# Wide weighted sums: block numbers loaded one step later; one-head rows added by identity product

## What was changed

In the four-head sums VectorE now does the first add of a group and the one-hots of the group after next, and only then loads eight block numbers: those of the other three adds of this group and of the next group's four and the first of the group after. The waits for each add stay. In the attention stage TensorE adds the gathered rows itself, by four products with the identity matrix into the same PSUM bank, and waits for the rows; ScalarE copies the bank to SBUF, and VectorE begins with the leaky ReLU.

```diff
+    def mark(self, ins):
+        ins.then_inc(self.s.h, 1)
+        self.k += 1
+
+    def all_done(self):
+        n = self.s.at(self.k)
+        self.eng.wait_ge(self.s.h, n if self.j is None else self.j * self.per + n)
...
+                    def add(r, u, b):
+                        o = table[:, bass.ds(b * both, both)]
+                        return V.tensor_tensor(o, o, spot(r, u), ALU.add)
+
+                    def first_add(n, r, b):
+                        dve.wait_ge(products_made.h, products_made.done(n))
+                        c.mark(add(r, 0, b))
+                        hots(n + 2, (r + 2) % RING)
+
+                    def other_adds(r, bs):
+                        c.all_done()
+                        for u in range(1, GROUP):
+                            c.mark(add(r, u, bs[u - 1]))
+                            c.all_done()
+                        dve.sem_inc(added.h, 1)
+
+                    def trip(j, last=False):
+                        for r in range(0, RING, 2):
+                            bs = numbers_at(dve, brow, j * per_trip + (r * GROUP + LEAD + 1), 2 * GROUP, BLOCKS)
+                            other_adds(r, bs[0:3])
+                            first_add(j * RING + (r + 1), r + 1, bs[3])
+                            other_adds(r + 1, bs[4:7])
+                            if not (last and r == RING - 2):
+                                first_add(j * RING + (r + 2), (r + 2) % RING, bs[7])
+
                     for r in range(2):
                         hots(r, r)
-                    with dve.Fori(0, trips) as j:
+                    first_add(0, 0, numbers_at(dve, brow, LEAD, GROUP, BLOCKS)[0])
+                    with dve.Fori(0, trips - 1) as j:
                         c.open(j, per_trip)
-                        for r in range(RING):
-                            n = j * RING + r
-                            if r % 2 == 0:
-                                bs = numbers_at(dve, brow, j * per_trip + (r * GROUP + LEAD), 2 * GROUP, BLOCKS)
-                            dve.wait_ge(products_made.h, products_made.done(n))
-                            for u in range(GROUP):
-                                o = tables[u % len(tables)][:, bass.ds(bs[r % 2 * GROUP + u] * both, both)]
-                                add = V.tensor_tensor(o, o, spot(r, u), ALU.add)
-                                if u == 0:
-                                    hots(n + 2, (r + 2) % RING)
-                                c.link(add, running=len(tables) - 1 if u < GROUP - 1 else 0)
-                            dve.sem_inc(added.h, 1)
-                    c.close(trips)
-                    if one:
-                        c.link(V.tensor_tensor(tables[0], tables[0], tables[1], ALU.add))
+                        trip(j)
+                    c.close(trips - 1)
+                    trip(trips - 1, last=True)
...
-                            gp.wait_ge(logits_made.h, logits_made.done(n - BATCH))
+                            gp.wait_ge(products_made.h, products_made.done(n - BATCH))
...
-                            last = T_.matmul(part(bank(r % 2), u), part(OT[r % RING], u), T2[:, bass.ds(bs[u] * DIM, DIM)], start=False, stop=u == GROUP - 1)
+                            T_.matmul(part(bank(r % 2), u), part(OT[r % RING], u), T2[:, bass.ds(bs[u] * DIM, DIM)], start=False, stop=False)
+                        for u in range(GROUP):
+                            pe.wait_ge(rows_in[r % DEEP][u].h, rows_in[r % DEEP][u].at(32 * j + (16 * (r // DEEP) + 16)))
+                            last = T_.matmul(part(bank(r % 2), u), ident[:, :], part(R[r], u, both)[:, 0:DIM], start=False, stop=u == GROUP - 1)
...
+                        n = j * HOLD + r
+                        if not tail:
+                            act.wait_ge(products_made.h, products_made.done(n))
+                            act.wait_ge(logits_made.h, logits_made.done(n - 2))
+                            S_.activation(M[r % 2], bank(r % 2), ACT.Copy).then_inc(laid.h, 1)
...
-                        dve.wait_ge(products_made.h, products_made.done(n))
-                        for u in range(GROUP):
-                            dve.wait_ge(rows_in[r % DEEP][u].h, rows_in[r % DEEP][u].at(32 * j + (16 * (r // DEEP) + 16)))
-                        c.link(V.tensor_tensor(split(m), split(bank(r % 2)), split(R[r], both)[:, :, 0:DIM], ALU.add))
-                        dve.sem_inc(laid.h, 1)
+                        dve.wait_ge(laid.h, laid.done(n))
...
```

More of the change, by code:

```diff
@@ L1630, in weighted_sums @@
             O = [T2[:, 8256 + r * GROUP * P:8256 + (r + 1) * GROUP * P] for r in range(RING)]
-            tables = [T1[:, k * BLOCKS * both:(k + 1) * BLOCKS * both] for k in range(1 + one)]
+            table = T1[:, 0:BLOCKS * both]
             w = width // heads
@@ L1727, in _ @@
                     V.tensor_scalar(less_place, dloc[:, :], -1.0, None, ALU.mult).then_inc(vv_done.h, 1)
-                    c.link(V.memset(T1[:, 0:len(tables) * BLOCKS * both], 0.0))
+                    c.link(V.memset(T1[:, 0:BLOCKS * both], 0.0))
                     for s in (hots_made, added):
@@ L1908, in _ @@
                     hots_made.lead(act)
+                    laid.lead(act)
                     def hots(m, q):
@@ L1954, in _ @@
                     dve.sem_inc(vv_done.h, 1)
-                    for s in (logits_made, laid, added):
+                    for s in (logits_made, added):
                         s.lead(dve)
@@ L2034, in _ @@
                     with dve.Fori(1, trips) as j:
-                        c.open(j - 1, 120 + HOLD)
+                        c.open(j - 1, 120)
                         for r in range(HOLD):
```

## What the kernel has to compute

```python
def _gatv2(x, src, dst, e_attr, Wl, bl, Wr, br, We, att, bias, heads, c, concat):
    n = x.shape[0]
    xl = (x @ Wl + bl).reshape(n, heads, c)
    xr = (x @ Wr + br).reshape(n, heads, c)
    ee = (e_attr @ We).reshape(-1, heads, c)
    m = xl[src] + xr[dst] + ee
    m = jnp.where(m > 0, m, NEG * m)
    alpha = _seg_softmax(jnp.einsum('ehc,hc->eh', m, att), dst, n)
    out = jax.ops.segment_sum(alpha[:, :, None] * xl[src], dst, num_segments=n)
    out = out.reshape(n, heads * c) if concat else out.mean(axis=1)
    return out + bias
...
h = _gatv2(x, src, dst, edge_attr, Wl1, bl1, Wr1, br1, We1, att1, cb1, H, HID, True)
h = _prelu(_bn(h, bng1, bnb1), pa)
h = _gatv2(h, src, dst, edge_attr, Wl2, bl2, Wr2, br2, We2, att2, cb2, 1, OUT, False)
```

## Where the time went without the edit

| | |
|---|---|
| median of 3 runs | 9947.58 us (9944.02 to 9957.34) |
| the profiled execution, its own time | 9961.86 us |
| its span in the trace | 9960.1 us |
| busy over the span: TensorE, VectorE, ScalarE, GpSimd | 72%, 67%, 30%, 67% |
| granted TensorE clock, mean | 0.804 |
| wide sums, 4515 to 5145 us: busy TensorE, VectorE, ScalarE, GpSimd; clock | 422, 407, 428, 368 of 630 us; 0.99 |
| attention, 5800 to 6000 us: the same | 163, 151, 99, 138 of 200 us; 0.69 |
| attention, first 40 us (5260 to 5300): TensorE; clock | 39.6 of 40 us; 0.50 |

### One profiled run, no edit

The page is one execution under the profiler, slowest core; times in us unless marked ns, Lnnn a source line. Parts: engine busy times, 40 slices in busy tenths (PEclk is TensorE's granted clock), DMA queues, the critical chain, the costliest instruction groups (busy, mean ns, idle before and its releaser), DMA issues. The chain is left out here.

```text
span 9960.1 us, 173991 instructions
## 1 busy us (share of the span) xinstructions
PE 7158.1 (72%) x38263; PEld 5836.4 (59%) x38264; DVE 6675.2 (67%) x13753; ACT 3033.9 (30%) x10001; POOL 6665.3 (67%) x6506
## 2 busy tenths in 40 slices
PE   4876454368886777766667888768777788878887
PEld 3775444357776555544455555556666666656665
DVE  6886555454444899996667777766666666676666
ACT  2432000011111000006663454544333343334333
POOL 1587888757773577755537667547775777757776
PEclk7997666555556999989996666689998999889998
DMA  5665666632222677765533333234443444434444
GB/s 155 136 123 108 114 116 108 112 98 81 81 82 40 198 247 246 247 203 175 175 117 102 95 95 97 69 114 153 153 156 129 157 152 155 152 125 159 153 152 145
DMA packets 804655, 1363.10 MB, mean 137 GB/s; under 512 B 161620, under 2 KB 526081, under 8 KB 763681
## 3 DMA queue, kind: packets, MB, share of 16 engines
q1 hardware_dynamic: 503920, 894.19, 27.2%
q0 software_dynamic: 300464, 466.34, 19.9%
HBM read 1077.32 MB, written 283.56 MB: 137 GB/s over the span
## 5 line engine op out<-in xcount | busy, mean ns | idle before, releaser
L2204 POOL DMA_INDIRECT T<-gather_d,srci x1260 | 1230.7, 977 | 680.7 <-issue 381.8
L2204 POOL DMA_INDIRECT LG<-gather_d,srci x1248 | 1224.3, 981 | 380.3 <-issue 378.8
L1399 POOL DMA_INDIRECT T<-wide_d,srci x832 | 853.4, 1026 | 462.8 <-issue 245.6
L1161 DVE TENSOR_TENSOR T<-T,PS 128x129 f32 (+1 forms) x2930 | 759.8, 286 | 569.4 <-PE PS L2260 499.4
L1186 POOL DMA_INDIRECT T<-gather_d,srci x832 | 797.3, 958 | 348.6 <-issue 253.2
L764 POOL DMA_INDIRECT added_d<-T,slots x544 | 848.4, 1560 | 177.9 <-issue 128.1
L2333 DVE TENSOR_TENSOR_SCAN T<-T,PS 128x512 f32<-128x512 f32 x624 | 796.6, 1277 | 149.6 <-issue 100.1
L1807 POOL DMA_INDIRECT T<-gather_d,srci x624 | 617.1, 989 | 360.1 <-issue 166.1
L2247 PE MATMUL PS<-T 128*128 128x128 f32 x5016 | 765.9, 300 | 94.3 <-DVE T L2340 94.1
L2291 ACT ACTIVATE T<-PS 128x512 f32<-128x512 f32 x627 | 374.5, 597 | 1364.6 <-PE PS L2247 1364.6
L720 PE MATMUL PS<-T 128*128 128x128 f32 x1664 | 361.3, 385 | 581.7 <-DVE T L744 581.4
(11 more groups left out here) (338 smaller groups left out, 17080.3 us busy)
## 6 DMA issues: line engine op xcount, KB each, us to landing
T<-quads_d SPq DMA_DIRECT2D x315, 1024.0 KB
T<-edge_rows_d SPq DMA_DIRECT2D x210, 512.0 KB
edge_rows_d<-T SPq DMA_DIRECT2D x208, 512.0 KB, 2.9
onehot_t_d<-T SPq DMA_DIRECT2D x208, 256.0 KB, 3.7
T<-onehot_t_d SPq DMA_DIRECT2D x208, 256.0 KB
H<-onehot_t_d SPq DMA_DIRECT2D x208, 256.0 KB
T<-gather_d,srci POOLq DMA_INDIRECT x2716, 2.5
T<-in_ea SPq DMA_DIRECT2D x832, 36.0 KB
```

Of the source, the lines that this page charges most:

```text
L1161: c.link(V.tensor_tensor(o, o, products[u], ALU.add), running=len(tables) - 1 if u < 3 else 0)
L1399: gp.indirect_dma_start(part(R[n % deep], u, width), None, table[:, :], bass.IndirectOffsetOnAxis(ap=srci[:, k:k + 1], axis=0)).then_inc(r ...
L2204: gp.indirect_dma_start(part(R[n % DEEP], u), None, gather_d[:, :], bass.IndirectOffsetOnAxis(ap=srci[:, k:k + 1], axis=0)).then_inc(rows_ ...
```

## A guess before measuring

VectorE was taken to set the pace in both changed stages, with GpSimd's gathers next in attention. The stages' savings add, 35 + 75 = 110 us less, giving 9838 us, between 9775 and 9945.

## Timing with the edit

Change in run time: +0.17%.

The changed kernel takes 9973.06 us (median of 18 runs, 9958.89 to 9993.10) against 9955.60 us of the kernel before (18 runs, 9944.02 to 9968.53): ratio 1.0017, interval 1.0011 to 1.0024. It is slower by some 17 us, where 110 us less had been forecast. The profiled execution took 9984.73 us, its span is 9982.9 us, and the mean granted TensorE clock rose from 0.804 to 0.830.

The account below looks back on a forecast made before the run.

Parts of the forecast that it names:

- 35 us in the four-head sums: Wide weighted (four-head) sums: moving the load later saves about 0.35 us per pair of groups, for 104 pairs about 35 us.
- 75 us in the attention stage: Attention stage: of about 119 us that gathers wait for products over both row buffers, 75 us would be won.
- the hole ahead of the first add: Four-head sums: VectorE's first add comes after 1.05 us when eight numbers must be loaded, otherwise after 0.33 us.
- The same load: Attention stage: load behind a 0.69 us reduction; next add starts 0.97 us after the reduction began, 0.28 us late.
- 0.72 us a pair: Four-head sums: extra wait per pair of groups for loading eight numbers; about 0.35 us of it counted as saved.
- VectorE sets the pace of the attention stage: Attention: VectorE's batch falls from 44.5 us to about 38 us; then GpSimd's gathers, 40 us a batch, stand in the way.
- TensorE's clock would rise: Attention: added identity products, 1.65 us a group at the mixed clock, fill the rows and raise the clock; no size given.
- The path to a slower kernel that was named: Attention: TensorE stays at mixed clock, 6.2 us a group instead of 5.56, loses about 135 us, near 10,045 us; slower 0.15.

## Review

### Why the prediction was wrong

The forecast added two savings, 35 us in the four-head sums and 75 us in the attention stage, and came to 9838 us. The kernel took 9973.06 us, 17 us more than before. The main cause: every load of eight block numbers into VectorE's registers became three times as long, 1.84 us instead of 0.60, because it now starts one number past a multiple of eight. Over 104 loads this is 130 us. With the same late loads reading a copy of the row that starts at a multiple of eight, the load took 0.60 us again, the stage was 119 us shorter than in the changed kernel, and the kernel took 9860.14 us (0.9899 of before, 0.9882 to 0.9915).

**VectorE sets the pace of the four-head sums, and the hole ahead of the first add is the load.** This held. With the old order and only the start of the loads moved by one or two numbers, each load became 1.25 us longer and the stage grew from 623.7 to 775.6 us.

**"The same load" behind queued work leaves 0.28 us of its length to be seen.** Here the prediction failed. It carried the load's price over from the attention stage, where eight numbers start four past a multiple of eight and take 0.59 to 0.61 us. In the changed sums the first number is one past. The diff shows it in the start of the load (`LEAD + 1` instead of `LEAD`), and it was read as a matter of order alone. The stage went from 623.7 to 728.2 us instead of losing 35. At the old price of the load, 0.21 us of it was left to be seen inside a trip of the loop and 0.62 us where the loop's branch stands ahead of it. The Trainium skill, in "DMA: Bandwidth & Descriptors", section "Latency and other measured facts", gives about 600 ns as the floor of a `tensor_load`. The traces do not agree with it as a floor, and the measurement decides: in the kernel before a load of four numbers took 346 ns and one of eight 597 in the four-head sums.

**Of 0.72 us a pair, 0.35 us would be saved.** For the load itself this was nearly right at its old price, but a cost beside it was put at nothing. With late loads at multiples of eight, the group of a pair that has the load took 3.12 us instead of 3.44, 0.32 us less. The other group took 2.73 us instead of 2.57, because its one-hot comparison took 0.59 us in the mean instead of 0.43: 151 of 210 comparisons now started with more than 0.15 us of a GpSimd multiplication to go, 40 before, and in the traces such a comparison ends some 0.28 us after the multiplication does. So 0.16 us a pair was left, and the stage took 608.8 us, 15 less than before. The 0.72 us was itself read from one pair, with a hole of 1.05 us; in every second pair the hole was 1.35 us.

**VectorE sets the pace of the attention stage, and without its 0.69 us addition the gathers do.** This held. The gathers' wait for freed buffers fell from 119 us to 15 (both row buffers), and VectorE waits for ScalarE's copies. With the identity product alone, GpSimd's gathers and the 0.30 us between them fill 199 of 200 us. Predicted were 75 us; the stage lost 84 us in the changed kernel's trace, and 93 us with the identity product alone, where the gathers waited only 5 us for freed buffers and the kernel took 9870.12 us (0.9913 of before, 0.9897 to 0.9930). How much of this the shorter work of VectorE gave, and how much the faster products at the risen clock, was not separated.

**TensorE's clock would rise with the added products.** It did: the granted clock of the stage was 0.63 to 0.70 in windows of 200 us before and 0.86 to 0.96 after, near the higher of its two levels (2.4 GHz) for most of the time, with TensorE busy for some 178 of 200 us instead of 165. The path to a slower kernel that was named, TensorE held at its mixed clock and short of time, did not come about. The slower kernel came from a path that was not named.

So the parts add up: 104.5 us lost in the sums and 84 us won in the attention leave some 20 us, and the medians differ by 17.

### What to carry to other kernels

When an edit shifts which numbers one register load covers, look at where in the row it starts as well as at when it runs: moving a load out of the way is worth little if the shift makes it three times as long, and a copied row restores its price. Register loads are not counted as busy; ask for their records by line and compare their length before trusting a hole marked "issue". A move can also be paid for by a neighbour: here half of what the late load could save went to a comparison that came to lie beside another engine's work. A net near nothing in a change of two parts is to be split by stage first: here it was +104 and -84 us.

### What the runs showed of the hardware

A load of eight 32-bit numbers from on-chip memory to VectorE's registers took 594 to 615 ns in the four-head sums where its first number was a multiple of eight in its row, and 591 to 620 ns in the attention stage, four past it. One past and two past it took 1841 to 1892 ns, with queued work ahead of it or none. Other starts were not tried. It had not been expected that a start moved by 4 or 8 bytes makes the load three times as long while one moved by 16 bytes does not, nor that queued work ahead of it leaves its length as it is.

A long load does not always tell of its start. In each trace 23 of TensorE's loads of eight at multiples of eight, at 184 to 278 us, took 1.58 to 1.95 us. In the kernel before the 16 DMA engines were busy all of that time (share 1.00), and the next twelve such loads, from 280 to 320 us at a share of 0.30, took 0.59 to 0.60 us. Whether the transfers make them long was not tested. In the four-head sums they do not tell the loads apart: the share was 0.54 before with loads of 0.60 us, 0.51 with 1.84 us in the changed kernel, and 0.61 with late loads of 0.60 us at multiples of eight.

VectorE's one-hot comparison (two inputs in on-chip memory, 128x256) took 416 to 433 ns. When it started with more than 0.15 us of a GpSimd multiplication to go, it ended 276 to 286 ns after that multiplication's end, in all five traces but for one or two comparisons at the start of the stage. That the one waits for the other is read from these times and was not tested by a run.
